# Compact operands for the 16-column heads, and a 64-column weight in the last recurrence steps, in a kernel of four cross-attention layers

**Trace summary.** One profiled execution on the slowest core, in us unless ns is written; L12 is line 12 of the kernel. 1 busy time (PEld: TensorE's weight loads), 2 busy tenths in 40 slices (PEclk: granted clock), 3 DMA queues, 4 the chain that ended last, 5 costly groups with the idle time before them and its releaser, 6 DMA issues.

```text
span 1699.8 us, 36608 instructions
## 1 busy us (share of the span) xinstructions
PE 1494.0 (88%) x13690; PEld 1108.7 (65%) x13690; DVE 1060.7 (62%) x2333; ACT 1119.1 (66%) x3398; POOL 64.8 (4%) x121
## 2 busy tenths in 40 slices
PE   5889949998799888999988899998899999887777
PEld 4878326666567656677766667776676776665555
DVE  2443866666477777767677767767776767675000
ACT  2442778887577788777677767677777767774111
POOL 1010000000100000000000000000000000000000
PEclk9998979999899999999999999999999999998555
DMA  9332000000322012212101211201111210100000
GB/s 336 126 115 87 0 0 1 1 1 1 112 60 79 26 51 75 64 39 76 51 27 51 76 48 55 76 26 51 51 51 51 75 52 27 51 27 1 13 16 22
DMA packets 67678, 91.24 MB, mean 54 GB/s; under 512 B 3440, under 2 KB 56688, under 8 KB 67120
## 3 DMA queue, kind: packets, MB, share of 16 engines
q1 hardware_dynamic: 67248, 88.13, 16.2%
q0 software_dynamic: 256, 0.79, 0.2%
HBM read 72.12 MB, written 16.78 MB: 52 GB/s over the span
## 4 chain that ended last, share of the span: by engine, by line
PE 63%; ACT 16%; DVE 10%; issue 10%; DMA 1%; POOL 1%; ACTq 0%; DVEq 0%; POOLq 0%
PE ps L1043 15%; PE ps L1285 10%; PE ps L1050 9%; PE ps L1311 8%; PE ps L1057 8%; PE ps L1350 4%; PE ps L1270 3%; DVE arena L986 3%; ACT dAm L501 2%; PE ps L1142 2%; DVE arena L840 2%; ACT arena L633 2%; ACT L602 1%; ACT R L685 1%; ACT arena L640 1%
## 5 line engine op out<-in xcount | busy, mean ns | idle before, releaser
L1043 PE MATMUL ps<-W,arena 128*128 128x128 f32 x2976 | 443.7, 284 | 29.2 <-ACT arena L633 15.5
L1043 PEld LDWEIGHTS ps<-W,arena 128*128 128x128 f32 x2976 | 342.0, 148 | 175.2 <-issue 131.9
L633 ACT ACTIVATE arena<-ps,nmax 128x512 f32<-128x512 f32 x640 | 434.8, 686 | 2.1 <-DVE nmax L976 1.6
L640 ACT COPY arena<-ps 128x512 f32<-128x512 f32 x320 | 187.3, 585 | 207.4 <-PE ps L1043 203.0
L976 DVE TENSOR_REDUCE nmax<-ps 128x1 f32<-128x512 f32 x320 | 206.1, 686 | 114.9 <-PE ps L1285 74.8
L986 DVE COPY arena<-ps 128x512 f32<-128x512 f32 x320 | 213.9, 687 | 50.7 <-PE ps L1043 23.0
L1285 PE MATMUL ps<-W,arena 32*128 32x512 f32 x1280 | 183.4, 640 | 30.0 <-DVE arena L986 27.5
L1311 PE MATMUL ps<-arena 128*32 128x128 f32 x5120 | 173.8, 277 | 27.9 <-ACT arena L640 27.9
L979 DVE TENSOR_REDUCE nmax<-ps 128x2 f32<-128x1024 f32 x160 | 193.7, 1211 | 0.0
L1050 PE MATMUL ps<-arena,W 128*128 128x128 f32 x1344 | 177.8, 286 | 5.7 <-ACT arena L560 5.0
L1057 PE MATMUL ps<-W,arena 128*128 128x256 f32 (+1 forms) x704 | 170.9, 382 | 4.3 <-ACT arena L596 3.6
(11 more groups left out here) (195 smaller groups left out, 1551.2 us busy)
## 6 DMA issues: line engine op xcount, KB each, us to landing
W<-keys SPq DMA_DIRECT2D x48, 512.0 KB, 3.7
arena<-values SPq DMA_DIRECT2D x48, 512.0 KB, 4.8
keys<-arena SPq DMA_DIRECT2D x16, 448.0 KB, 3.3
values<-arena SPq DMA_DIRECT2D x16, 448.0 KB, 3.9
W<-keys SPq DMA_DIRECT2D x16, 256.0 KB, 2.8
arena<-values SPq DMA_DIRECT2D x16, 256.0 KB, 3.2
W<-in_pack SPq DMA_DIRECT2D x1, 3947.0 KB, 20.3
W<-in_pack SPq DMA_DIRECT2D x1, 2246.0 KB, 10.2
```

Of the source, the lines that this page charges most:

```text
L633: nc.scalar.activation(Pr[:, a, :], ps[:, a, :], ACT.Exp, bias=nmax[:, u % 32:u % 32 + 1], accum_out=den[:, u % 32:u % 32 + 1]).then_inc(s ...
L640: nc.scalar.copy(PT[:, (4 * Q + a) % 8, :, :].rearrange("p k n -> p (k n)"), psT).then_inc(sem("u_ev_act"), 1)
L1043: ins = nc.tensor.transpose(dst[:, k * P:(k + 1) * P], src[:, k * P:(k + 1) * P], ident)
```

**Starting point.**

| what | before |
|---|---|
| time, median of 3 runs (lowest, highest) | 1708.76 us (1704.13, 1709.43) |
| the profiled execution's own time, its span | 1701.59 us, 1699.8 us |
| TensorE busy, VectorE busy, ScalarE busy | 1494.0, 1060.7, 1119.1 us |
| TensorE busy from 700 to 800 us, granted clock | 97.43 us, 1.00 |
| TensorE busy from 1560 us to the end (139.8 us), granted clock | 100.46 us, 0.50 |
| chain that ended last: TensorE, ScalarE, VectorE, issue | 63%, 16%, 10%, 10% |
| mean of ScalarE's copy of one quad's values (L649) | 265 ns |

**Computes.**

```python
# layer 1 (H, DK = 8, 16); layer 2 is alike, with 16 heads and normed inputs
Qh = (Q @ W_q).reshape(b, lq, H, DK)
...
attn = softmax(einsum('bqhd,bkhd->bhqk', Qh, Kh) / sqrt(DK))
ctx = einsum('bhqk,bkhd->bqhd', attn, Vh).reshape(b, lq, H * DV)
attn_out = ctx @ W_o
...
# layer 3, after its attention: x is (4, 512, 256), a state is (4, 64)
U = (xn @ W_in.T + b_in) @ Bmat
def step(s, u_t):
    s = silu(s @ A.T) + u_t
    return (s, s)
_, states = scan(step, zeros, U.transpose(1, 0, 2))
x = residual + einsum('tbs,sh->bth', states, Cmat)
```

**Change tried.** Queries of layers 1 and 2 are projected without zeros into half as many columns, and two scaled copies with a mask per partition (`half16q`) spread them to even and odd heads. The value product of an even and an odd quad takes the same 32 columns of values; the even result is kept by ScalarE times one mask, and the odd one is added times the other mask by VectorE, which takes the place of ScalarE's copy of the odd quad. Reciprocals are written for 128 columns instead of 256 and transposed once instead of twice; the product with them and the output projection have half the width. Apart from that, the weight of the last 128 recurrence steps has 64 columns instead of 128.

```diff
-        ("wq1", KD * 256), ("wo1", 512), ...
-        ("wq2", KD * 512), ("wo2", 4 * 256), ...
+        ("wq1", KD * 128), ("wo1", 256), ...
+        ("wq2", KD * 256), ("wo2", 2 * 256), ...
+        ("eyeb", NB), ("half16", 2),
...  ScalarE, queries
-                    src = psX[i][:, 0:4 * P] if l is L2 else psX[i][:, D:2 * D]
-                    ins = nc.scalar.activation(qT[b][:, 0:l.quads, :]..., src, ACT.Copy, scale=l.scale)
+                    src = psX[i][:, D:D + l.width]
+                    if l is L0:
+                        ins = nc.scalar.activation(qT[b][:, 0:l.quads, :]..., src, ACT.Copy, scale=l.scale)
+                    else:
+                        for e in range(2):
+                            ins = nc.scalar.activation(qT[b][:, e:l.quads:2, :], src.rearrange("p (g n) -> p g n", g=l.groups),
+                                                       ACT.Identity, scale=half16q[:, e:e + 1])
...  ScalarE, keep_values
+                if l.dh == 16 and q % 2:
+                    return
+                if l.dh == 16:
+                    nc.scalar.activation(ov[o % 2][:, 0:P], psT[:, 0:P], ACT.Identity,
+                                         scale=col("half16", 0)).then_inc(sem("u_cv"), 1)
+                else: (the copy of before)
...  VectorE, chain_of
+                if l.dh == 16:
+                    nc.vector.tensor_copy(rdw[:, 0:P].rearrange("p (g e n) -> p e g n", g=4, e=2), ...)
+                if l.dh == 16:
+                    nc.vector.tensor_tensor(oT[i][:, wq, :], ov[o % 2][:, 0:P], X[:, D:D + P], ALU.mult)
...  VectorE, after maxima(Q, 1) and before scan(4 * Q + 1)
+            def keep_odd_values(Q):
+                G, q = QUADS[Q]
+                o = OCTET_AT[G, q // 2]
+                if LAYERS[STAGES[G][1]].dh == 32 or q % 2 == 0:
+                    return
+                dve.wait_ge(sem("u_pv"), Q + 1)
+                dve.wait_ge(sem("u_cv"), Q)
+                nc.vector.scalar_tensor_tensor(ov[o % 2][:, 0:P], psT[:, 0:P], col("half16", 1), ov[o % 2][:, 0:P], ALU.mult,
+                                               ALU.add).then_inc(sem("u_cv"), 1)
+                if Q:
+                    keep_odd_values(Q - 1)
...  TensorE
-                dst = psX[i] if l is L2 else psX[i][:, D:]
-                proj_T(dst, f"wq{LAYERS.index(l)}", xT[i], l.quads)
+                proj_T(psX[i][:, D:], f"wq{LAYERS.index(l)}", xT[i], l.groups)
-                turn(X[:, D:], rdw, 2)
+                turn(X[:, D:], rdw, 1 if l.dh == 16 else 2)
-                proj(X[:, D:2 * D], f"wo{li}", oT[i], D, 4 if l is L2 else 2)
+                proj(X[:, D:2 * D], f"wo{li}", oT[i], D, l.groups)
-                        first = l.head(q, g) * l.dh
+                        first = l.key_group(q) * P + 32 * g
-                mm(psR[:, NB * j:NB * (j + 1)], W[0:S3, a3:a3 + P], R2[0:S3, j, :], ...)
+                mm(psR[0:S3, NB * j:NB * (j + 1)], W[0:S3, a3:a3 + S3], R2[0:S3, j, :], ...)
```

More of the change, by code:

```diff
@@ L111, in pack_plan @@
         ("wq0", KD * 256), ("wo0", KD * 256), ("lng0", KD), ("lnb0", KD),
-        ("wq1", KD * 256), ("wo1", 512), ("w1", KD * 256), ("w2", KD * 256), ("b1", KD), ("b2", 256),
-        ("wq2", KD * 512), ("wo2", 4 * 256), ("qg2", KD), ("qb2", KD), ("bo2", 256),
+        ("wq1", KD * 128), ("wo1", 256), ("w1", KD * 256), ("w2", KD * 256), ("b1", KD), ("b2", 256),
+        ("wq2", KD * 256), ("wo2", 2 * 256), ("qg2", KD), ("qb2", KD), ("bo2", 256),
         ("wq3", KD * 256), ("wo3", KD * 256), ("bq3", KD), ("bo3", 256),
@@ L116, in pack_plan @@
         ("at3", S3), ("cmat3", 256),
-        ("eyeb", NB),
+        ("eyeb", NB), ("half16", 2),
     ]
@@ L219, in build @@
         rden = sb("rden", [P, 8])
+        half16q = sb("half16q", [P, 2])
         arena = sb("arena", [P, 17920])
@@ L575, in queries @@
                 else:
-                    src = psX[i][:, 0:4 * P] if l is L2 else psX[i][:, D:2 * D]
-                    ins = nc.scalar.activation(qT[b][:, 0:l.quads, :].rearrange("p q n -> p (q n)"), src, ACT.Copy,
-                                               scale=l.scale)
+                    src = psX[i][:, D:D + l.width]
+                    if l is L0:
+                        ins = nc.scalar.activation(qT[b][:, 0:l.quads, :].rearrange("p q n -> p (q n)"), src, ACT.Copy,
+                                                   scale=l.scale)
+                    else:
+                        for e in range(2):
+                            ins = nc.scalar.activation(qT[b][:, e:l.quads:2, :], src.rearrange("p (g n) -> p g n", g=l.groups),
+                                                       ACT.Identity, scale=half16q[:, e:e + 1])
                 ins.then_inc(sem(f"{l.name}_qT"), 1)
@@ L645, in keep_values @@
                 o = OCTET_AT[G, q // 2]
+                l = LAYERS[STAGES[G][1]]
+                if l.dh == 16 and q % 2:
+                    return
                 act.wait_ge(sem("u_pv"), Q + 1)
@@ L648, in keep_values @@
                     act.wait_ge(sem("on"), o - 1)
-                nc.scalar.copy(ov[o % 2][:, q % 2 * P:(q % 2 + 1) * P], psT[:, 0:P]).then_inc(sem("u_cv"), 1)
+                if l.dh == 16:
+                    nc.scalar.activation(ov[o % 2][:, 0:P], psT[:, 0:P], ACT.Identity,
+                                         scale=col("half16", 0)).then_inc(sem("u_cv"), 1)
+                else:
+                    nc.scalar.copy(ov[o % 2][:, q % 2 * P:(q % 2 + 1) * P], psT[:, 0:P]).then_inc(sem("u_cv"), 1)
             def scan(i):
@@ L774, in weights @@
                 nc.vector.tensor_scalar(bq3[:, :], w("bq3"), L3.scale, None, ALU.mult)
+                nc.vector.tensor_scalar(half16q[:, :], w("half16"), L1.scale, None, ALU.mult)
                 nc.vector.tensor_copy(cm[0:S3, :], W[0:S3, PLAN["cmat3"][0]:PLAN["cmat3"][0] + D]).then_inc(sem("weights"), 1)
@@ L920, in chain_of @@
                     dve.wait_ge(sem("rdT"), o)
-                nc.vector.tensor_copy(rdw.rearrange("p (h n) -> p h n", h=8), wide(rden[:, :], 32)).then_inc(sem("rdw"), 1)
+                if l.dh == 16:
+                    nc.vector.tensor_copy(rdw[:, 0:P].rearrange("p (g e n) -> p e g n", g=4, e=2),
+                                          rden[:, :].rearrange("p (e g) -> p e g", e=2).unsqueeze(3).to_broadcast([P, 2, 4, 16])
+                                          ).then_inc(sem("rdw"), 1)
+                else:
+                    nc.vector.tensor_copy(rdw.rearrange("p (h n) -> p h n", h=8), wide(rden[:, :], 32)).then_inc(sem("rdw"), 1)
                 yield step["on"]
@@ L924, in chain_of @@
                 dve.wait_ge(sem("rdT"), o + 1)
-                nc.vector.tensor_tensor(oT[i][:, 2 * wq:2 * wq + 2, :].rearrange("p a n -> p (a n)"), ov[o % 2], X[:, D:],
-                                        ALU.mult).then_inc(sem("on"), 1)
+                if l.dh == 16:
+                    nc.vector.tensor_tensor(oT[i][:, wq, :], ov[o % 2][:, 0:P], X[:, D:D + P], ALU.mult).then_inc(sem("on"), 1)
+                else:
+                    nc.vector.tensor_tensor(oT[i][:, 0:2, :].rearrange("p a n -> p (a n)"), ov[o % 2], X[:, D:],
+                                            ALU.mult).then_inc(sem("on"), 1)
                 if l.quads != 2 * (wq + 1):
@@ L1195, in queries @@
                 pe.wait_ge(sem(f"{l.name}_xT"), n)
-                dst = psX[i] if l is L2 else psX[i][:, D:]
-                proj_T(dst, f"wq{LAYERS.index(l)}", xT[i], l.quads).then_inc(sem(f"{l.name}_q"), 1)
+                proj_T(psX[i][:, D:], f"wq{LAYERS.index(l)}", xT[i], l.groups).then_inc(sem(f"{l.name}_q"), 1)
             def chain_of(o, b):
@@ L1220, in chain_of @@
                         pe.wait_ge(sem("u_out"), turn_side(G - 2))
-                turn(X[:, D:], rdw, 2).then_inc(sem("rdT"), 1)
+                turn(X[:, D:], rdw, 1 if l.dh == 16 else 2).then_inc(sem("rdT"), 1)
                 if l.quads != 2 * (wq + 1):
@@ L1225, in chain_of @@
                 pe.wait_ge(sem("on"), o + 1)
-                proj(X[:, D:2 * D], f"wo{li}", oT[i], D, 4 if l is L2 else 2).then_inc(sem(f"{l.name}_op"), 1)
+                proj(X[:, D:2 * D], f"wo{li}", oT[i], D, l.groups).then_inc(sem(f"{l.name}_op"), 1)
                 if li == 1:
@@ L1349, in _ @@
                     pe.wait_ge(sem("e_r"), j)
-                mm(psR[:, NB * j:NB * (j + 1)], W[0:S3, a3:a3 + P], R2[0:S3, j, :], start=False, stop=True,
+                mm(psR[0:S3, NB * j:NB * (j + 1)], W[0:S3, a3:a3 + S3], R2[0:S3, j, :], start=False, stop=True,
                    skip_group_check=True).then_inc(sem("e_z"), 1)
@@ L1388, in half @@
         return out
-    def spaced(m):
-        out = np.zeros((m.shape[0] // 16, 32, m.shape[1]), np.float32)
-        out[:, :16] = m.reshape(-1, 4, 2, 16, m.shape[1]).transpose(0, 2, 1, 3, 4).reshape(-1, 16, m.shape[1])
-        return out.reshape(-1, m.shape[1])
-    def split(m):
-        out = np.zeros((D, m.shape[1] // P, 2, 4, 2, 16), np.float32)
```

(8 more changed lines are left out.)

**After the run.** Change in run time: -4.2%.

| what | before | after |
|---|---|---|
| time, median of 4 runs (lowest, highest) | 1706.45 us (1703.83, 1709.43) | 1636.12 us (1633.74, 1636.64) |
| the profiled execution's own time, its span | 1701.59, 1699.8 us | 1636.14, 1634.3 us |
| mean granted clock of the profiled execution | 0.937 | 0.944 |
| from the first scores to the first lone step (442.9 to 1572.9, 442.1 to 1535.5 us) | 1130.0 us | 1093.4 us |
| of that, at 1.2 GHz by the clock records of the trace, about | 33 us | 27 us |

The ratio is 0.9584, with an interval of 0.9565 to 0.9604: the kernel is about 71 us faster. The two profiled spans differ by 65.5 us, and that divides into 36.6 us in the attention, 28.0 us in the lone steps and 0.9 us ahead of and behind them. The profiled execution of before (1701.59 us) was quicker than all four timed ones (median 1706.45 us), which is where the other 5 us are.

The account below looks back on a forecast made before the run. TensorE was taken to be nearly full through the attention quads, and the tail a pure chain at half clock. 31 us from attention plus 24 from the tail gave 1708.8 - 55 = 1654 us, range 1635 to 1682.

Parts of the forecast that it names:

- TensorE's removed work is 56 us: Attention quads, 16-column stages: 192 records of 128 columns, 96 of 256 and 48 transposes gone, 25.4 + 23.3 + 7.2 = 56 us.
- Only half to two thirds of it come back: Attention quads: of the 56 us some 31 return, as a loop through ScalarE runs only some tenths behind TensorE.
- The masked add on VectorE is mostly hidden: 16-column attention stages: the masked add moves to VectorE, which mostly waits for TensorE there; no size of its own given.
- The tail is a chain with no slack: Last recurrence steps: weight loads, product, ScalarE, 0.84 us a step at half clock; 127 steps save 26 us, counted as 24.
- a load goes by its columns: Tail weight loads: 0.8 ns a column, 1.6 at half clock; 64 fewer columns in two loads save about 0.2 us a step.
- The way to the other side: Scores start up to 0.9 us later in 48 odd quads, tail loads have a fixed price: about 1720 us; slower, chance 0.03.

**Why the prediction came out right, and where it was short.**

The change was forecast as 55 us faster (1654 us) and is 71 us faster (1636 us by the median), 1 us inside the lower edge of the stated range of 1635 to 1682 us. The mechanism held. That the range held was close: all misses of the sum went the same way. The 18 us between forecast and median add up from 5.6 us in the attention, 4 in the last steps, 0.9 ahead of and behind them, 4.8 by which the profiled execution of before was quicker than the median, and 2.3 by which the median of before moved from 1708.8 to 1706.45 us. The last two, 7 us, are differences between executions of one kernel, which no step of the forecast was about.

The main cause of the gain is TensorE's small products of the 16-column heads: with each of them made twice, and all else as changed, 45 of the 71 us were lost, and the kernel was as slow as with the last steps alone changed (1679 and 1681 us). Some of the 45 may be the clock's: in the traces the attention was 41.1 us longer with 7 us more at 1.2 GHz, and where the clock stayed up a layer 1 stretch of four stages took 55.9 us with the products made twice, 56.0 before and 52.9 in the changed kernel. The second cause is the narrower weight in the lone recurrence steps, 28.0 us by the two traces and 25 us when it was the only change.

Point by point:

- *TensorE's removed work is 56 us.* Right in kind: the groups' busy time fell by 51.5 us.
- *Only half to two thirds of it come back, 31 us, since a loop through ScalarE is close behind.* The share held, at its upper end: the attention stretch shortened by 36.6 us in the traces, 65% of the 56, at much the same time at 1.2 GHz (33 and 27 us). Of the terms of the sum this one was mis-sized most: 31 us was taken from near the lower end. In a quad where the product lies on TensorE's path all of it came back: an output projection shorter by 0.87 us made its quad shorter by 0.87 us. The discount was read from a quad in which ScalarE ends 0.4 us before the next scores start, but the change shortens ScalarE's path too: it no longer waits for the values of the odd quads, and the sum counted only the copies that go. With wait and copy put back alone the kernel lost 16 us. Of these the loop itself accounts for some 6: a layer 1 stretch at full clock was 0.8 us longer and a layer 2 stretch 0.6 us, and there are four of each. Its trace spent 20 us more of the attention at 1.2 GHz, some 9 us of time by the price told in the last section. That a limit besides TensorE's work is near did show: with another 20 us of TensorE's products left out, the layer 1 and layer 2 stretches at full clock gave back 0.9 and 1.5 us in a chunk, some 10 us in all.
- *The masked add on VectorE is mostly hidden.* Roughly right: with both TensorE's and ScalarE's parts put back, the kernel was 9 us slower than with the last steps alone changed. That is about the most that the additions cost, since part of it goes with 10 us more at 1.2 GHz in the trace; the masked add by itself was not tried.
- *The tail is a chain with no slack, and a load goes by its columns, 24 us.* Right: two loads fell from 0.50 to 0.28 us, the step from 0.84 to 0.63 us, 28.0 us in all over 127 steps. I had taken off a little for safety that wasn't needed. The Trainium skill, page "TensorE: Matmul & The Clock Gate", section "LDWEIGHTS (loading the stationary operand)", states that a load takes its number of columns divided by 1.2 in ns, whatever the contraction. The traces agree that the columns set it, and at the full clock on the figure too: four float32 loads of 128 columns took 0.42 us, 0.8 ns a column. At the clock of 1.2 GHz they do not: 128 columns fewer in the two loads of a step took away 0.22 us, 1.7 ns a column.
- *The way to the other side, a price of the load that does not depend on its width and scores that start later,* did not happen: the loads became shorter with their width, and the layer 1 stretch, in which every second quad has the masked add, shortened by 3.15 us.

The remaining 5 us between the traces (65.5 us) and the medians (70.3 us) go with the clock of the execution that was profiled: seven later runs of the kernel before had mean granted clocks between 0.931 (1710.03 us) and 0.937 (1700.15 us), and the profiled one had 0.937 (1701.59 us).

**What to carry to other kernels.**

Padding that makes one layout fit all stages is paid on the engine that sets the pace, product by product: count the records, and where they lie between two steps of a full engine expect most of the time back (about two thirds over the whole attention here). Before a discount is made for a second engine that is close behind, look at what the change takes from that engine's own loop, its waits included. In a chain of tiny dependent products the weight loads can be most of a step (0.50 of 0.84 us here), so cut the weight to the columns that are read. When parts of a change are put back one by one, compare stretches at the same granted clock before adding up the totals.

**What the runs showed of the hardware.**

TensorE's clock made up much of some small differences. In the run in which ScalarE makes one more copy of 128 by 128 in each odd quad of the 16-column heads, TensorE was busy for 3.14 of the 5 us before 1400 us, in a quad with a GELU, and then had little more than half of its clock in the next stretch. The view by stretch, with start and end, length, busy time and count of TensorE, its weight loads, VectorE, ScalarE and GpSimd, granted clock, share of the DMA engines and GB/s:

```profile
1395.00:1400.00 5.00, 3.14 (x51) 2.53 (x48) 3.33 (x8) 4.96 (x13) 0.00 (x0) 1.00 0.00 0
1400.00:1408.00 8.00, 7.35 (x61) 4.86 (x61) 5.11 (x12) 3.73 (x13) 0.55 (x1) 0.57 0.01 2
```

Such falls from 2.4 to 1.2 GHz come in all these traces and not at the same places: in the changed kernel TensorE was busy for 3.35 of the 5 us at the same place of this quad, and it kept its clock. What decides between the two is not shown here. The page "TensorE: Matmul & The Clock Gate" of the Trainium skill, in "Part 1: The HAM clock gate (the "warmup" mystery)", says that the array runs at half rate unless it is kept active; the fall above agrees with it, behind 3.14 busy us of 5. The falls go with longer stretches: with both the products made twice and ScalarE's wait and copy put back, a layer 2 stretch took 117.83 us at a mean clock of 0.94, where it took 113.74 us at 1.00 with the products alone, though the two also differ in ScalarE's work. The cleanest price comes from two kernels that are the same up to the last recurrence steps: in the attention the one took 9.5 us longer with 22 us more at 1.2 GHz, while their stretches at full clock agreed (56.01 and 56.00 us for layer 1 in the third chunk). That is 0.44 us for each us at 1.2 GHz, an estimate from these two traces. So the added copy of 0.3 us on another engine, made 48 times, came with 7 us although the layer 1 and layer 2 stretches of the third chunk, which stayed at full clock, were only 0.0 and 0.6 us longer: the granted clock has to be read before a difference of a few us is put down to an engine's work.
